# Score order in the first attention, and another end for the second causal attention

## The diff under test

In the first attention a pair's four score matmuls are issued as column A, row B, row A, column B, and the semaphore that hands the row scores to VectorE is raised by row A. In the second attention the output steps that follow a batch are issued ahead of the value matmuls of their chunk. The third batch's steps run some chunks earlier (its router after the fourth batch's output). For the fourth batch the moves by DMA and the round trip of the inverses are replaced by matmuls against a 0/1 matrix (`spread`), which put numerators and sums on the partitions where the output projection wants them, in PSUM; VectorE inverts the sums there. The last group's output, its projection, layer norm, transposes, stores and router go by halves of 256 tokens; the first half needs the first two key chunks alone.

```diff
             def row_scores(i, c, p, u):
                 r = i % NB
                 name = ("rows", i, c * 2 + p)
-                if u == 0:
+                if u == 1:
                     bank_free(*name)
                 rows = slice(u * P // 2, u * P // 2 + QK)
                 last = pe.matmul(bank(*name)[:, u * T:(u + 1) * T], qs[r][rows, p, c * P:(c + 1) * P], ks[r][rows, p, :],
                                  start=True, stop=True)
-                if u == 1:
+                if u == 0:
                     last.then_inc(s_s, 1)
...
             def pair(i, c, p):
                 more = i + 2 < GROUPS
-                for u in range(2):
-                    col_scores(i, c, p, u)
-                for u in range(2 if more else 0):
-                    row_scores(i + 2, c, p, u)
+                col_scores(i, c, p, 0)
+                if more:
+                    for u in (1, 0):
+                        row_scores(i + 2, c, p, u)
+                col_scores(i, c, p, 1)
...
+        spread = m.sb("spread", [P, 2, 3 * P // 2])
...
-            return [(a // AROUND - 1 - n, a % AROUND + n * AROUND) for n in range(2) if 0 <= a // AROUND - 1 - n < B]
+            return [(a // AROUND - 1 - n, a % AROUND + n * AROUND) for n in range(2) if 0 <= a // AROUND - 1 - n < B - 2]
+        EARLY = {"invert": 3, "products": 8, "y0": 9, "y1": 10, "stats": 11, "root": 12, "result": 13, "turn": 14, "router": 15}
+        def last_but_one(i, c, step):
+            return i * KC + c - (B - 1) * AROUND == EARLY[step]
+        def last(i, c, step):
+            return i * KC + c == GROUPS * KC + step
...
+        END = (s_exp, GROUPS * NST)
+        at_end = {("l", B - 2): (pST[0], END), ("y", B - 1, 0): (pST[1], END), ("y", B - 1, 1): (pST[2], END),
+                  ("t", B - 1, 0): (pS[place[("t", B - 2, 0)] % BANKS], (s_xT, (B - 1) * DC)),
+                  ("t", B - 1, 1): (pS[place[("t", B - 2, 1)] % BANKS], (s_xT, (B - 1) * DC)),
+                  ("l", B - 1, 0): (pST[0], (s_lc, B - 1)), ("l", B - 1, 1): (pST[1], (nm.s_r, (B - 1) * BT + 2))}
...
+        def spread_at(side, n):
+            return spread[:, n, P // 2 * (1 - side):P // 2 * (1 - side) + P]
...
-            o_move(GROUPS - 1)
             x_store(B - 2)
-            inverses_out(B - 1)
-            inverses_in(B - 1)
             xT_store(B - 2)
-            x_store(B - 1)
-            xT_store(B - 1)
-            sp.wait_ge(s_out, 16 * B)
...
+            def spread_out(i, first, final):
+                for n, name in enumerate(("num", "den")):
+                    if first:
+                        bank_free(name, 0)
+                    one = pe.matmul(bank(name, 0)[:, :], spread_at(i % 2, n), osb[i % NG][:, :], start=first, stop=final)
+                if final:
+                    one.then_inc(s_sp, 1)
+            def spread_half(i, h, first, final):
+                if first:
+                    bank_free("both", h)
+                for n in range(2):
+                    one = pe.matmul(bank("both", h)[:, n * T // 2:(n + 1) * T // 2], spread_at(i % 2, n), osb[i % NG][:, h * T // 2:(h + 1) * T // 2],
+                                    start=first and n == 0, stop=final, skip_group_check=True)
+                if final:
+                    one.then_inc(s_sp, 1)
+            def last_output(h):
+                pe.wait_ge(s_oT, (B - 1) * DC + 2 + h)
+                bank_free("y", B - 1, h)
+                for t in range(2):
+                    for c in range(DC):
+                        one = pe.matmul(bank("y", B - 1, h)[:, t * D:(t + 1) * D], oT[:, c, (2 * h + t) * P:(2 * h + t + 1) * P], wsb[:, c, :],
+                                        start=(c == 0), stop=(c == DC - 1))
+                one.then_inc(s_y, 1)
+            def last_turn(h):
+                pe.wait_ge(nm.s_xn, B + h)
+                bank_free("t", B - 1, h)
+                for c in range(DC):
+                    for t in range(2):
+                        one = pe.transpose(bank("t", B - 1, h)[:, (c * 2 + t) * P:(c * 2 + t + 1) * P], nm.xn[0][:, 2 * h + t, c * P:(c + 1) * P], ident[:, :])
+                one.then_inc(s_tp, 1)
+            def last_router(h):
+                bank_free("l", B - 1, h)
+                pe.wait_ge(s_xT, (B - 1) * DC + (h + 1) * DC)
+                for t in range(2):
+                    for c in range(DC):
+                        one = pe.matmul(bank("l", B - 1, h)[:, t * E:(t + 1) * E], xT[:, c, (2 * h + t) * P:(2 * h + t + 1) * P], gsb[:, c, :],
+                                        start=(c == 0), stop=(c == DC - 1))
+                one.then_inc(s_lg, 1)
+            def ending(i, c):
+                for h in range(2):
+                    if last_but_one(i, c, f"y{h}"):
+                        output(B - 2, h)
+                if last(i, c, -5):
+                    pe.wait_ge(s_spset, 1)
+                    pe.wait_ge(s_o, GROUPS - 2)
+                    spread_out(GROUPS - 4, True, False)
+                    spread_out(GROUPS - 3, False, True)
+                if last(i, c, -3):
+                    pe.wait_ge(s_o, GROUPS - 1)
+                    for h in range(2):
+                        spread_half(GROUPS - 2, h, True, False)
+                if last_but_one(i, c, "turn"):
+                    for d in range(DC):
+                        turn(B - 2, d)
...
+                    for b, q in before(i, c):
+                        behind(b, q)
+                    if last(i, c, -1):
+                        pe.wait_ge(s_o0, 1)
+                        spread_half(GROUPS - 1, 0, False, True)
                     if i >= 0 and c > 0:
                         values(i, c - 1)
                     elif i > 0:
                         values(i - 1, KC - 1)
                     if c == 0 and -1 <= i < GROUPS - 1:
                         turn_maxima(i + 1)
-                    for b, q in before(i, c):
-                        behind(b, q)
+                    ending(i, c)
             values(GROUPS - 1, KC - 1)
-            for c in range(AROUND + 6):
-                for b, q in before(GROUPS, c):
-                    behind(b, q)
+            pe.wait_ge(s_o, GROUPS)
+            spread_half(GROUPS - 1, 1, False, True)
+            last_output(0)
+            last_output(1)
+            router(B - 2)
+            for h in range(2):
+                last_turn(h)
+                last_router(h)
         @block.scalar
...
+                    if last(i, c, -2):
+                        act.wait_ge(s_pv, (GROUPS - 1) * KC + 2)
+                        wait(act, s_os[NG - 1], (B - 1) * 32)
+                        act.copy(osb[NG - 1][:, 0:T // 2], pO[:, 0:T // 2]).then_inc(s_o0, 1)
+                    if last_but_one(i, c, "turn"):
+                        for d in range(DC):
+                            turned(B - 2, d)
+            act.wait_ge(s_pv, GROUPS * KC)
+            act.copy(osb[NG - 1][:, T // 2:T], pO[:, T // 2:T]).then_inc(s_o, 1)
+            for h in range(2):
+                act.wait_ge(s_tp, (B - 1) * DC + h + 1)
+                act.wait_ge(s_lg, B - 1)
+                act.wait_ge(s_xTo, (B - 1) * 16)
+                act.copy(xT[:, :, h * T // 2:(h + 1) * T // 2], bank("t", B - 1, h)[:, :].rearrange("p (c t) -> p c t", c=DC)).then_inc(s_xT, DC)
         @block.vector
...
+            def last_products(c, h):
+                cols = slice(h * T // 2, (h + 1) * T // 2) if c else slice(0, T)
+                num_in, den_in = (bank("both", h)[:, 0:T // 2], bank("both", h)[:, T // 2:T]) if c else (bank("num", 0)[:, :], bank("den", 0)[:, :])
+                dve.wait_ge(s_sp, c + 1 + h)
+                if c == 0:
+                    dve.wait_ge(s_y, (B - 1) * 2)
+                dve.reciprocal(share[:, c, cols], den_in).then_inc(s_den, 1)
+                dve.wait_ge(s_den, c + h + 1)
+                dve.tensor_tensor(oT[:, c, cols], num_in, share[:, c, cols], ALU.mult).then_inc(s_oT, 1)
+            def last_residual(h):
+                b = B - 1
+                if h == 0:
+                    dve.wait_ge(s_x, B * 16)
+                    dve.wait_ge(nm.s_xn, b)
+                dve.wait_ge(s_y, b * 2 + h + 1)
+                dve.tensor_tensor(nm.r[0][:, 2 * h:2 * h + 2, :], bank("y", b, h)[:, :].rearrange("p (t d) -> p t d", d=D),
+                                  xin[:, 2 * h:2 * h + 2, :], ALU.add).then_inc(nm.s_r, 2)
+                dve.wait_ge(nm.s_r, b * BT + 2 * h + 2)
+                for t in (2 * h, 2 * h + 1):
+                    dve.bn_stats(nm.st[:, t, :], nm.r[0][:, t, :]).then_inc(nm.s_bn, 1)
+                dve.wait_ge(nm.s_bn, b * BT + 2 * h + 2)
+                for t in (2 * h, 2 * h + 1):
+                    dve.bn_aggr(nm.mv[0][:, t, :], nm.st[:, t, :]).then_inc(nm.s_mv, 1)
...
+            def last_result(h):
+                dve.wait_ge(s_out, (B - 1) * 16)
+                dve.wait_ge(s_tp, (B - 1) * DC)
+                dve.wait_ge(nm.s_rstd, B + h)
```

(94 more changed lines are left out.)

## The computation

```python
# layer 0
attn = softmax(einsum('bhqd,bhkd->bhqk', q, k) * scale)
attn = attn * tril                                   # mask after the softmax
x = layernorm(x + einsum('bhqk,bhkd->bhqd', attn, v) @ Wo + bo)
x = layernorm(x + experts_top4_of_32(x))
# layer 1
att = softmax(where(causal, -1e9, einsum('bhqd,bhkd->bhqk', q, k) / 4))
x = layernorm(x + einsum('bhqk,bhkd->bhqd', att, v) @ w_out.T)
router_logits = x @ gate_w.T                          # the two best experts of all tokens together
x = layernorm(x + ffn_two_experts(x))
```

## Where the time went without the edit

| what | us |
|---|---|
| median time | 1090.05 |
| the profiled execution's own time, and its span | 1094.57, 1092.8 |
| TensorE, VectorE, ScalarE busy, 140 to 160 (first attention; of 20) | 19.73, 17.17, 15.90 |
| VectorE row maxima, mean of 128, and idle before them, in all | 1.22, 28.9 |
| second attention: granted TensorE clock 826 to 846; 850 to 858; 882 to 890 | 0.50; 1.00; 0.50 |
| eight transposes of a batch (859.85); a copy of half of it; router (862.59) | 1.97; 0.58; 3.55 |
| copy of the last group's output 128x512 (857.57) | 0.58 |

### Its profile

The page is one execution under the profiler, slowest core; times in us unless marked ns, Lnnn a source line. Parts: engine busy times, 40 slices in busy tenths (PEclk is TensorE's granted clock), DMA queues, the critical chain, the costliest instruction groups (busy, mean ns, idle before and its releaser), DMA issues. The chain is left out here.

```text
span 1092.8 us, 17252 instructions
## 1 busy us (share of the span) xinstructions
PE 884.2 (81%) x5320; PEld 586.4 (54%) x5321; DVE 641.6 (59%) x1546; ACT 464.6 (43%) x1000; POOL 412.1 (38%) x561
## 2 busy tenths in 40 slices
PE   7918999999943399999705789899999639999996
PEld 4603333434332278888503455456565528899995
DVE  3628888898436655555374685867672235544354
ACT  2203776767710533333301155555554225444442
POOL 3831554546410177654075554322222129000000
PEclk9955999999975799999956889899786769999998
DMA  6997545651115656559257968565522346000000
GB/s 198 339 236 135 100 85 97 122 98 50 59 46 223 162 164 183 167 155 145 94 166 229 303 167 245 131 199 132 148 74 72 90 158 198 1 20 19 0 19 19
DMA packets 107217, 143.45 MB, mean 131 GB/s; under 512 B 29872, under 2 KB 69168, under 8 KB 106928
## 3 DMA queue, kind: packets, MB, share of 16 engines
q1 hardware_dynamic: 97120, 110.27, 36.7%
q0 software_dynamic: 7680, 20.98, 8.1%
q10 hardware_dynamic: 2352, 11.39, 3.3%
HBM read 84.67 MB, written 52.95 MB: 126 GB/s over the span
## 5 line engine op out<-in xcount | busy, mean ns | idle before, releaser
L795 DVE TENSOR_REDUCE a_mx<-a_pS 128x2 f32<-128x1024 f32 x128 | 153.0, 1220 | 28.9 <-PE a_pS L612 28.2
L772 ACT ACTIVATE a_pt<-a_pST 128x512 f32<-128x512 f32 x256 | 135.6, 599 | 56.7 <-PE a_pST L627 55.2
L1477 DVE CUSTOM_DVE_ANT_0 a_pS<-a_pS,a_hide 128x128 f32<-128x128 f32 (+3 forms) x256 | 118.8, 516 | 29.7 <-PE a_pS L1267 28.8
L1453 ACT ACTIVATE a_pt<-a_pST 128x512 f32<-128x512 f32 (+3 forms) x256 | 99.3, 438 | 73.9 <-PE a_pST L1279 70.8
L1964 POOL DMA_INDIRECT e_xin<-x,moe_token x96 | 91.0, 948 | 77.3 <-POOLq L1661 35.4
L2210 DVE TENSOR_TENSOR f_h_low<-f_h,f_h_high 128x512 fp32r<-128x512 f32 x64 | 51.6, 807 | 96.6 <-ACT f_h_high L2157 96.6
L1267 PE MATMUL a_pS<-a_k,a_q 96*128 96x128 f32 (+3 forms) x256 | 87.2, 374 | 19.3 <-DMA a_k<-k_parts 11.1
L1279 PE MATMUL a_pST<-a_q,a_k 100*128 100x512 f32 (+3 forms) x256 | 97.9, 406 | 4.5 <-ACT a_pt L1453 4.3
L612 PE MATMUL a_pS<-a_k,a_q 48*128 48x512 f32 x256 | 66.0, 461 | 28.9 <-DMA a_vr<-v 22.1
L1638 POOL TENSOR_SCALAR_AFFINE_SELECT a_pt<-a_pt 128x512 f32<-128x512 f32 x64 | 41.2, 644 | 127.5 <-ACT a_pt L1453 127.4
L1605 POOL DMA_INDIRECT a1c_y<-expert_rows,routed_slots x64 | 62.2, 972 | 55.6 <-POOLq L77 37.4
(11 more groups left out here) (213 smaller groups left out, 1850.4 us busy)
## 6 DMA issues: line engine op xcount, KB each, us to landing
a_q<-q_parts SPq DMA_DIRECT2D x64, 192.0 KB, 4.8
expert_rows<-e_yout SPq DMA_DIRECT2D x24, 512.0 KB, 3.5
a_k<-k_parts SPq DMA_DIRECT2D x32, 192.0 KB, 5.7
moe_gate_up<-gate_up ACTq DMA_DIRECT2D x1, 6144.0 KB, 18.3
a_k<-k_parts SPq DMA_DIRECT2D x16, 384.0 KB, 5.8
q_parts<-p_hi SPq DMA_DIRECT2D x16, 256.0 KB, 4.0
k_parts<-p_hi SPq DMA_DIRECT2D x16, 256.0 KB, 3.7
a_vr<-v SPq DMA_DIRECT2D x32, 128.0 KB, 5.9
```

The source lines that it names most:

```text
L772: act.activation(pt[c][:, j, :], pST[n % 3][:, :], ACT.Exp, scale=SCALE).then_inc(s_exp, 1)
L795: dve.tensor_reduce(mx[i % 2][:, :, p * KC + c], bank("rows", i, k)[:, :].rearrange("p (u t) -> p u t", u=2), AX.X, ALU.max).then_inc(s_mx, 1)
L1453: act.activation(pt[c][:, j, :], pST[n % 3][:, c * P:T], ACT.Exp, scale=SCALE).then_inc(s_exp, 1)
L1477: dve.tensor_tensor_reduce(scores, scores, hide[:, T - (c + 1) * P:T], 1.0, 2 * NEG, ALU.add, ALU.max, mx[i % 2][:, u, p * KC + c:p * KC + ...
```

## On the chip

New time over old: 0.9887, so faster.

The changed kernel takes 1077.92 us, the median of four executions (1072.79 to 1082.66), beside 1089.8 us for the kernel before in the same session. The ratio is 0.9887, 95% interval [0.9846, 0.9929]: faster by 1.1%, some 12 us. The profiled execution took 1078.63 us, its span is 1076.9 us. Ratios and their intervals are of the fast executions, those within 1.5% of their kernel's fastest, while times in microseconds are medians of all of them, and the trace of the run with the second attention's change alone is not used, since its execution lay outside that (1096.86 us, fastest 1077.88).

What follows compares the result with a forecast made beforehand. The prediction took TensorE to set the first attention's pace and the stretch from last values to last logits to bound the second's end. 1090 less 5 less 2 gave 1083 us, between 1075 and 1091.

Steps and rivals of the forecast that it cites:

- First attention, forecast 5 us: First attention, between two head pairs: row scores fill TensorE's wait before column score B, 5 us gained of up to 8.
- the whole hole: First attention: TensorE's wait of about 0.5 us before column score B, once for each of 16 groups, up to 8 us.
- Second attention, forecast net gain 2 us: Second attention's end: 30.2 us becomes about 19, a gain of 11, less 9 for work put before the last values.
- The third batch's deferred router: Second attention, after the last values: the delayed router counted at 3.6 us within the new end's 19 us.
- the scaling behind it: Second attention's end, listed after the delayed router: scaling counted at 0.9 us of the new end's 19 us.
- the final store and copy: Second attention's end, last item of the path: final store and copy counted at 1.5 us of the 19 us.
- The other terms: Second attention's end: copy 0.4, spreading 1.1, reciprocal 2.0, product 0.5, second half's output 2.0, transposes, copies and routers 7 us.
- The work moved ahead: Second attention, before the last values: spreading and earlier batch's transposes, together 9 us, up to 15 at the lower clock.
- The spreading's rows: Second attention, before the last values: spreading weighs 28 records of 0.25 us, 7 us at full clock.
- the transposes: Second attention, before the last values: the earlier batch's transposes, some 2 us of the 9 us added there.
- The way to a slower time: Added matmuls at the lower clock cost 15 us against 11 gained, VectorE takes back first attention's gain: 1094 us; slower 0.14.
- The round trip of the inverse sums: Second attention's end: the round trip through memory for the inverse sums goes, part of cutting 30.2 us to about 19.

Runs made afterwards that it cites:

- the new end alone: The kernel after, with the first attention's order put back and the output steps behind the values again: 1084.17 us, ratio 0.9939 of the kernel before.

## Looking back

### Why the prediction was right in its range, with both of its terms mis-sized

**The main cause.** The kernel is 12 us faster (ratio 0.9887, interval [0.9846, 0.9929]), by the traces mainly through the new end of the second attention. From the copy of the last group's output to the first reduction of the next stage passed 30.4, 31.8 and 31.1 us in three traces with the old end, and 18.1 and 16.1 us in two with the new one: 14.0 us less, for 6.9 us of work that moved ahead of the last value matmuls (18.9 to 25.8 us for the last two groups, both at a granted clock of 1.00). That is 7.1 us net; with the new end alone the time fell by 0.61% [0.25, 0.97], 6.7 us. The first attention's order gives 3.6 us by its trace. Together that is 10.7 us of the 12. The timed run of that order alone, 0.65% [0.08, 1.22], shows that it counts, but its interval is too wide to rank the two parts; that the end is the larger rests on the traces.

**First attention, forecast 5 us: right in its mechanism, somewhat large.** The forecast said that TensorE loses about 0.5 us per group where two pairs follow each other and column score B waits for an exponential, that row scores would fill the hole, and that VectorE would then limit the groups with layer-norm work. With the order alone changed, the first batch's groups came 0.45 us closer (11.62 to 11.16), the later ones mostly 0.10 to 0.27 and the last two none: 3.56 us from the first group's copy to the last one's. The step that was sized wrongly is how much of the hole the later groups give back: of 8 us for the whole hole the forecast took off 3, and 4.4 were missing, with the last two groups. That VectorE is what limits them the trace shows for two of them, in which it was busy 11.34 of 11.51 us; for the others it stays open.

**Second attention, forecast net gain 2 us: mis-sized, 7 us measured.** Both sides of that sum missed in the same direction.
- From the last value matmuls to the last logits the forecast put 19 us in place of 30.2; the kernel after needs 15.7 (850.53 to 866.22). Two terms make up the difference. The third batch's deferred router was put on the path with 3.6 us, its length at half clock, and the scaling behind it with 0.9. In the trace the router took 1.85 us, at a clock of 1.00, and ran beside the residual and layer norm of the two halves: 2.64 us pass from the end of the second output projection to the first transposes, in place of 4.5. And the final store and copy were put at 1.5 us, where only a copy of 0.17 follows. The other terms held: reciprocal of 256 columns forecast 2.0, measured 1.76; spreading 1.1 and 1.13; output 2.0 and 1.99; transposes, copies and routers by halves 7 and 7.1 (859.09 to 866.22).
- The work moved ahead was forecast to cost 9 us at full clock and up to 15 at half. It cost 6.9 at full clock. The spreading's rows there come to 6.8 us (3.70, 1.99 and 1.08 in the trace), near the 7 forecast; the transposes took 1.09, and the 2 us put for them is their length at half clock (1.97 at 0.50 in the kernel before). The rest is that these rows overlap the matmuls behind them: TensorE's busy time grew by 7.0 us and its idle time did not change.

**The way to a slower time** that the forecast named was that the added matmuls run at half clock and cost 15 us against the 11 gained. No trace shows them wholly at that clock, so this price stays open. In the trace of the kernel after they ran at 1.00. With the new end alone the last two groups took 29.1 us at 0.90 and 0.86, beside 18.9 and 18.8 us for the old end at full clock, and 24.6 and 24.5 in two traces in which the old end had 0.50 and then 0.83 or 0.85; over its executions that kernel was still 0.61% faster.

**The time.** 1083 us was forecast, 1077.92 measured, within 1075 to 1091. One term was too large by 1.4 us and the other too small by 5, so the sum came nearer than its terms, which is luck in part. The round trip of the inverse sums was named as what goes; the runs show that it alone was not what held the end. With it left out, the stretch from the last group's copy to the last logits fell only from 30.1 to 27.9 us, because the third batch's router and logits stood in the same queues until 8.6 us behind that copy. With the third batch moved ahead and the round trip kept, the stretch stayed at 30.1 us and the time at 1.0015 of before. The forecast's sum did not see that two waits of nearly equal length ended there together, and that both had to go. Of the 14.5 us that the change saves in that stretch, 8.9 lie ahead of the last output projection (12.80 to 3.87 us), where the two waits were; the other 5.6 lie behind it (17.32 to 11.76), where the work now goes by halves. No run separates the halves from the rest.

One theory formed on the first two traces fell: 5.6 us of their difference stood in the second attention's middle, where the kernel after had a higher granted clock (0.94, and 0.88 before). With the output steps in front of the values alone the kernel took 1.0023 [0.9974, 1.0073] of the time before, and kernels without that move needed from 121.9 to 129.0 us for the same stretch. That part of the difference was scatter.

On the round trip, the Trainium skill, page "DMA: Bandwidth & Descriptors", section "Anatomy of one DMA — SWDGE (gpsimd) path", gives a transfer on that path, which GpSimd issues, a fixed cost of about 2 us, most of it until the write is confirmed. The trace of the kernel before shows much the same for stores that SyncE issued: the two stores of the inverses took 1.9 us from issue to landing (median). The load was issued at 864.68, 2.56 us after the first store at 862.12, and the products began 4.34 us after that.

### What to carry to other kernels

At the end of a stage, list every chain that must finish, not only the longest: with two of nearly the same length, taking away one gave 2.2 us here or nothing, and the change that took away both, and split the rest into halves, gave 14.5. When adding up such a path, take each length at the clock it will run at, and leave out what runs beside it. A small layout move by DMA with a round trip can be traded for matmuls against a 0/1 matrix; price what then has to run ahead of the last useful work, at both clocks. Here it met a TensorE with no room to spare and cost its full length, 6.9 us, for 14 us behind. Between two uses of one scarce buffer, issue work that waits for something else, and count on the next engine to take part of the gain.

### What the runs showed of the hardware

The granted clock of one and the same stretch changes from execution to execution, and a busy TensorE is no pledge of the full one. These are the fourteenth to the fifteenth group's copy in the kernel before, in the run with the first attention's order alone, and in the run without the round trip, which are alike up to there in the second attention (columns: window, length; busy us and records of TensorE, weight loads, VectorE, ScalarE, GpSimd; granted clock; DMA share, GB/s):

```profile
833.02:845.11 12.09, 11.98 (x50) 5.09 (x49) 0.00 (x0) 6.74 (x19) 2.90 (x5) 0.50 0.15 56
```

```profile
823.97:836.05 12.08, 11.97 (x50) 5.08 (x49) 0.00 (x0) 6.75 (x18) 2.90 (x5) 0.50 0.15 56
```

```profile
832.03:840.69 8.66, 7.31 (x49) 3.33 (x49) 0.99 (x2) 6.29 (x19) 3.44 (x5) 1.00 0.21 79
```

TensorE shows 11.98 of 12.09 us busy at 1.2 GHz, and 7.31 of 8.66 at 2.4 GHz. Nothing tried here decides which of the two an execution gets, so differences of 5 us between single traces were not read as effects. VectorE's reciprocal is costly by the column: 0.55 us for 64, 1.76 for 256 and 3.36 for 512 columns in the kernel before and after, some 6.3 ns for each further column.
